# Slots with experts between two attentions: slot norm on rows, tail by expert groups, queries and residual inside an unrolled combine

## The edit

The slot norm: the slot output projection is also computed transposed, with 128 (slot, batch) pairs on partitions, into one bank that first receives the slots' bias by an identity matmul. Mean and variance then come from `bn_stats` and `bn_aggr` on VectorE, two `tensor_scalar` normalize, and two transposes bring the rows back to the feature layout. Gain and bias are applied in three slices, and the first expert group waits for its own slice only. The value bias, multiplied by the output projection, is folded into the slots' bias ahead of time. The product that picks the softmax sums moves into the dispatch step of the last batch.

The tail: each expert group is copied, transposed back, added, and turned into keys and values by itself, between the down projections. The combine: three query pairs are made before the experts, five in the combine's steps 0 to 4. The residual x1 enters the output bank by an identity matmul, the moments and the final scaling read PSUM, the output banks rotate over three, the probabilities' transposes use one bank where they used two, the key masks are built four batches at a time, and the steps are unrolled on ACT, POOL and DVE, which had run the middle ones in a loop.

```diff
@@ -40,6 +40,7 @@
 HT = H // RT
 KR = P // RT
 EARLY_B = 4
+EARLY_Q = 3
...
+
+def out_bank(t):
+
+    return 5 + t % 3
...
@@ -705,6 +718,10 @@
             steps(pe, step, 4, 2, 0, B + 2, between)
             steps(pe, dispatch, 4, 2, 2, B + 1)
 
+            pe.wait_ge(s_res, B)
+            pe.wait_ge(s_x1T, B)
+            mm(bank[0][:, 0:1], slot("d_Wo"), slot("d_bv"), start=True, stop=True).then_inc(e_pe, 1)
+
             pe.wait_ge(d_pick, 2)
             pe.wait_ge(d_pT, B)
             for c in range(2):
@@ -725,44 +742,38 @@
 
 
 
-            def queries(n):
-
-                wait(pe, c_q, n - 1)
+            def queries(n, b):
+
                 for k in range(2):
-                    final = mm(bank[2 + n % 2][:, k * N:(k + 1) * N], slot("c_Wq"), x1T_all[:, 2 * n + k, :], start=True,
+                    final = mm(bank[b][:, k * N:(k + 1) * N], slot("c_Wq"), x1T_all[:, 2 * n + k, :], start=True,
                                stop=True)
                 final.then_inc(c_qps, 1)
 
-            flat = "p s b -> p (s b)"
-            pe.wait_ge(s_res, B)
-            pe.wait_ge(s_x1T, B)
-            queries(0)
-            pe.wait_ge(d_o, 2)
-            mm(bank[0][:, 0:S * B], slot("d_Wo"), dOT[:, :, :].rearrange("p b s -> p s b"), start=True,
-               stop=True).then_inc(e_pe, 1)
-            queries(1)
-            pe.wait_ge(e_chain, 1)
-            mm(bank[1][:, 0:S * B], const("mean"), eo[:, :, :].rearrange(flat), start=True, stop=True).then_inc(e_pe, 1)
-            queries(2)
+            half = S // 2
             pe.wait_ge(e_chain, 3)
             for c in range(2):
-                final = mm(bank[1][:, c:c + 1], esq.rearrange(flat)[:, c * P:(c + 1) * P], const("mean")[:, 0:1],
-                           start=True, stop=True)
-            final.then_inc(e_pe, 1)
-            queries(3)
-            queries(4)
-            pe.wait_ge(e_chain, 5)
-            pe.wait_ge(e_zero, 1)
-            mm(bank[1][:, 0:S * B], ones_f[:, :], ediag.rearrange("p c n -> p (c n)"), start=True,
+                mm(bank[1][:, c * D:(c + 1) * D], slot_all[:, c * half:(c + 1) * half, :].rearrange("p s b -> p (s b)"),
+                   ident, start=(c == 0), stop=False)
+            pe.wait_ge(d_o, 1)
+            for c in range(2):
+                mm(bank[1][:, c * D:(c + 1) * D], dOT[:, c * half:(c + 1) * half, :].rearrange("p s b -> p (s b)"),
+                   slot("d_Wo"), start=False, stop=(c == 1)).then_inc(e_pe, 1)
+            mm(bank[0][:, 0:S * B], slot("d_Wo"), dOT[:, :, :].rearrange("p s b -> p (s b)"), start=True,
                stop=True).then_inc(e_pe, 1)
-            queries(5)
-            pe.wait_ge(e_chain, 7)
-            pe.wait_ge(c_q, 6)
+            queries(0, 2)
+            queries(1, 3)
+            pe.wait_ge(c_q, 1)
+            queries(2, 2)
+            for c in range(2):
+                pe.wait_ge(e_xn, c + 1)
+                nc.tensor.transpose(bank[6 + c][:, 0:P], exn[:, c, :], ident).then_inc(e_pe, 1)
+            pe.wait_ge(c_q, EARLY_Q)
             for p in range(2):
...
             def up(g):
 
+                pe.wait_ge(e_h, min(g, 2) + 1)
                 wait(pe, e_in, 2 * (g - 1))
                 for k, w0 in ((2, 0), (4, FF)):
                     for e in range(EG):
...
@@ -781,10 +792,13 @@
 
             def down(g):
                 pe.wait_ge(e_ugT, g + 1)
+                wait(pe, e_yc, g - 1)
+                if g == 0:
+                    pe.wait_ge(e_chain, 7)
                 for f in range(NFC):
                     for e in range(EG):
                         w0 = 2 * FF + f * P
-                        final = mm(bank[0][e * ROW:(e + 1) * ROW, g * D:(g + 1) * D],
+                        final = mm(bank[g % 2][e * ROW:(e + 1) * ROW, 0:D],
                                    eugT[:, g % 2, f * P + e * ROW:f * P + (e + 1) * ROW],
                                    exp_sb[:, g * EG + e, w0:w0 + P], start=(f == 0), stop=(f == NFC - 1))
...
-            for g in range(GROUPS):
-                down(g)
-                if g + 2 < GROUPS:
-                    flip(g + 2)
-
+            def turn(g):
+
+                pe.wait_ge(e_yc, g + 1)
+                wait(pe, e_o2, g - 1)
+                nc.tensor.transpose(bank[2 + g % 2][:, 0:P], eyr[:, g, :], ident).then_inc(e_pe, 1)
+
+            def keys_and_values(g):
+
+                pe.wait_ge(e_o2, g + 1)
+                cols = slice(g * EG * B, (g + 1) * EG * B)
+                rows = eo2[:, g * EG:(g + 1) * EG, :].rearrange("p s b -> p (s b)")
+                mm(bank[6][:, cols], slot("c_Wk"), rows, start=False, stop=(g == GROUPS - 1)).then_inc(e_pe, 1)
+                mm(bank[5][:, cols], slot("c_Wv"), rows, start=(g == 0), stop=(g == GROUPS - 1)).then_inc(e_pe, 1)
+
+            down(0)
+            flip(2)
+            down(1)
             pe.wait_ge(e_in, 2 * GROUPS)
-            queries(6)
-            pe.wait_ge(e_chain, 8)
-            for g in range(GROUPS):
-                final = nc.tensor.transpose(bank[1][:, g * P:(g + 1) * P], eyr[:, g, :], ident)
-            final.then_inc(e_pe, 1)
-            mm(bank[0][:, 0:S * B], ident, slot("c_bk").to_broadcast([P, S * B]), start=True, stop=False)
-            queries(7)
-            pe.wait_ge(e_chain, 9)
-            mm(bank[0][:, 0:S * B], slot("c_Wk"), eo2[:, :, :].rearrange("p s b -> p b s"), start=False,
-               stop=True).then_inc(e_pe, 1)
-            mm(bank[1][:, 0:S * B], slot("c_Wv"), eo2[:, :, :].rearrange("p s b -> p b s"), start=True,
-               stop=True).then_inc(e_pe, 1)
-            pe.wait_ge(c_q, PAIRS)
+            turn(0)
+            flip(3)
+            down(2)
+            mm(bank[6][:, 0:S * B], ident, slot("c_bk").to_broadcast([P, S * B]), start=True, stop=False)
+            turn(1)
+            keys_and_values(0)
+            down(3)
+            turn(2)
+            keys_and_values(1)
+            turn(3)
+            keys_and_values(2)
...
-                    if t in (0, EARLY_B):
-                        pe.wait_ge(c_kb, 1 + (t > 0))
+                    if t % EARLY_B == 0:
+                        pe.wait_ge(c_kb, t // EARLY_B + 1)
                     wait(pe, c_sub, t)
+                    pe.wait_ge(c_q, t // 2 + 1)
...
+                    if t + EARLY_Q < PAIRS:
+                        wait(pe, c_q, t + EARLY_Q)
+                        queries(t + EARLY_Q, 7)
                 if has(-3):
 
-                    _, pc = later(j, p, -3)
-                    pe.wait_ge(c_pT, t - 2)
-                    pe.wait_ge(c_vo, t - 2)
-                    wait(pe, c_res, t - 4)
+                    jc, pc = later(j, p, -3)
+                    wait(pe, c_y, t - 5)
+                    if t == 4:
+                        pe.wait_ge(c_kb, B // EARLY_B)
+                    if t == 5:
+                        pe.wait_ge(c_q, PAIRS)
+                    pe.wait_ge(l_x1[pc], 16 * (jc + 1))
                     for h in range(2):
-                        o = bank[6 + pc][:, h * D:(h + 1) * D]
+                        o = bank[out_bank(t - 3)][:, h * D:(h + 1) * D]
+                        mm(o, ident, x1_in[:, pc, h * D:(h + 1) * D], start=True, stop=False)
+                        mm(o, ones_bf[:, :], row_parts[:, ROW_C:ROW_C + D], start=False, stop=False)
+                        if h == 0:
+                            pe.wait_ge(c_pT, t - 2)
+                            pe.wait_ge(c_vo, t - 2)
                         for c in range(2):
-                            mm(o, cPT[:, pc, c, h * P:(h + 1) * P], vo[:, pc, c, :], start=(c == 0), stop=False)
-                        final = mm(o, ones_bf[:, :], row_parts[:, ROW_C:ROW_C + D], start=False, stop=True)
+                            final = mm(o, cPT[:, pc, c, h * P:(h + 1) * P], vo[:, pc, c, :], start=False, stop=(c == 1))
                     final.then_inc(c_ops, 1)
                 if has(-2):
 
                     pe.wait_ge(c_p, t - 1)
-                    wait(pe, c_pT, t - 3)
+                    wait(pe, c_pT, t - 2)
                     for c in range(2):
                         for h in range(2):
-                            final = nc.tensor.transpose(bank[4 + p][:, c * N + h * P:c * N + (h + 1) * P],
+                            final = nc.tensor.transpose(bank[4][:, c * N + h * P:c * N + (h + 1) * P],
                                                         cp[:, p, c, h, :], ident)
                     final.then_inc(c_tps, 1)
...
-            def q_out(n):
+            def q_out(n, b):
 
                 act.wait_ge(c_qps, n + 1)
-                nc.scalar.activation(x1T_all[:, 2 * n:2 * n + 2, :].rearrange("p a n -> p (a n)"), bank[2 + n % 2][:, :],
+                nc.scalar.activation(x1T_all[:, 2 * n:2 * n + 2, :].rearrange("p a n -> p (a n)"), bank[b][:, :],
                                      ACT.Identity, bias=slot("c_bq")).then_inc(c_q, 1)
 
-            for n in range(6):
-                q_out(n)
-
```

(246 more changed lines are left out.)

## The computation

```python
def layernorm(x, g=1, b=0, eps=1e-5):                  # over the last axis (128)
    return (x - mean(x)) / sqrt(var(x) + eps) * g + b
def mha(q, k, v, Wq, bq, Wk, bk, Wv, bv, Wo, bo):       # 16 heads of 8
    qh, kh, vh = heads(q @ Wq + bq), heads(k @ Wk + bk), heads(v @ Wv + bv)
    return join(softmax(qh @ kh.T / sqrt(8)) @ vh) @ Wo + bo

# x: 16 batches x 256 tokens x 128
x = layernorm(x + gated_toeplitz_mixer(x))              # FFT convolution, 384 channels
q = slot_query                                          # 16 slots x 128, the same for every batch
o = q + mha(q, x, x, *dispatch_weights)                 # 16 batches x 16 slots x 128
h = layernorm(o, ln_g[slot], ln_b[slot])                # one expert per slot
u = silu(h[slot] @ W1[slot] + b1[slot])                 # 128 -> 512
g = silu(h[slot] @ Wg[slot] + bg[slot])
o = o + (u * g) @ W2[slot] + b2[slot]                   # 512 -> 128
out = layernorm(x + mha(x, o, o, *combine_weights))     # each token attends to the 16 slots
```

## Baseline

| what | value |
|---|---|
| time, median of 3 (lowest, highest) | 304.73 us (303.23, 305.19) |
| profiled execution: its own time, span | 303.82 us, 302.0 us |
| mean granted TensorE clock | 0.978 |
| PE busy | 278.5 us (92%) |
| DVE busy | 238.0 us (79%) |
| ACT busy | 163.9 us (54%) |
| POOL busy | 173.1 us (57%) |
| one output matmul instruction of the combine, 128x128 (two make one fp32 product), PE L842 | mean 301 ns |
| one residual addition of the combine, 128x256, DVE L1484 | 0.42 us |

### One profiled run, no edit

How to read it: one execution, slowest core, us unless ns; L and a number is a source line. 1 busy time by engine, 2 the same in 40 slices (tenths; PEclk the granted TensorE clock), 3 DMA queues, 4 the chain that set the end, 5 groups by cost and what they waited for, 6 DMA issues and landing times. The chain is left out here.

```text
span 302.0 us, 7048 instructions
## 1 busy us (share of the span) xinstructions
PE 278.5 (92%) x2125; PEld 239.5 (79%) x2125; DVE 238.0 (79%) x602; ACT 163.9 (54%) x390; POOL 173.1 (57%) x234
## 2 busy tenths in 40 slices
PE   8898999999999999999999879999999679999981
PEld 7677999999999999999998768885637467777761
DVE  4769999999999899998886856774464578999961
ACT  2445454565654555655555576761466324776763
POOL 3346888888988888988888300000100434677683
PEclk9999999999999999999999999999999958999998
DMA  6885042344342345342241014532000001222231
GB/s 197 152 300 186 2 156 85 122 147 156 122 145 77 132 148 155 123 138 90 103 141 53 17 55 156 190 105 73 0 0 2 2 0 35 89 87 86 79 103 52
DMA packets 19884, 30.68 MB, mean 102 GB/s; under 512 B 2579, under 2 KB 16278, under 8 KB 19862
## 3 DMA queue, kind: packets, MB, share of 16 engines
q1 hardware_dynamic: 19142, 29.55, 30.7%
q10 hardware_dynamic: 720, 0.85, 0.8%
HBM read 26.19 MB, written 4.20 MB: 101 GB/s over the span
## 5 line engine op out<-in xcount | busy, mean ns | idle before, releaser
L1340 DVE TENSOR_TENSOR shared<-psum,A_i 128x384 f32<-128x384 f32 x64 | 32.5, 549 | 3.4 <-PE psum L573 2.8
L1137 POOL TENSOR_TENSOR shared<-shared 128x768 f32<-128x768 f32 x16 | 29.5, 1842 | 8.5 <-DVE shared L1340 8.5
L1131 POOL TENSOR_TENSOR shared<-shared 128x768 f32<-128x768 f32 x16 | 29.5, 1844 | 5.8 <-DVE shared L1299 5.2
L1340 DVE TENSOR_TENSOR shared<-psum,A_r 128x384 f32<-128x384 f32 x64 | 31.2, 549 | 0.3
L1139 POOL TENSOR_TENSOR shared<-shared 128x768 f32<-128x768 f32 x16 | 29.2, 1822 | 0.2
L638 PE MATMUL psum<-dft_i_sb,shared 128*128 128x128 f32 x192 | 25.4, 282 | 1.9 <-ACT shared L961 1.3
L627 PE MATMUL psum<-main_sb,shared 128*128 128x128 f32 x192 | 25.8, 279 | 1.1 <-POOL shared L1131 1.1
L1167 POOL TENSOR_TENSOR shared<-shared,crec 128x512 f32<-128x512 f32 x16 | 16.9, 1057 | 16.5 <-DVE crec L1490 16.5
L638 PEld LDWEIGHTS psum<-dft_i_sb,shared 128*128 128x128 f32 x192 | 22.6, 191 | 3.7 <-issue 2.4
L627 PEld LDWEIGHTS psum<-main_sb,shared 128*128 128x128 f32 x192 | 24.0, 191 | 1.7 <-POOL shared L1131 1.5
L961 ACT ACTIVATE shared<-psum,main_sb 128x256 f32<-128x256 f32 x48 | 19.2, 472 | 10.5 <-PE psum L616 10.5
(11 more groups left out here) (208 smaller groups left out, 807.0 us busy)
## 6 DMA issues: line engine op xcount, KB each, us to landing
exp_sb<-experts SPq DMA_DIRECT2D x16, 768.0 KB, 4.3
x_sb<-x SPq DMA_DIRECT2D x16, 128.0 KB, 2.0
x_scratch<-x_sb SPq DMA_DIRECT2D x16, 128.0 KB, 1.7
tokens_in<-x_scratch SPq DMA_DIRECT2D x16, 128.0 KB, 2.0
x_sb<-x_scratch SPq DMA_DIRECT2D x16, 128.0 KB, 2.0
out<-shared SPq DMA_DIRECT2D x16, 128.0 KB, 1.7
xT_sb<-xT SPq DMA_DIRECT2D x14, 128.0 KB, 2.3
shared<-bias SPq DMA_DIRECT2D x4, 256.0 KB, 2.7
```

What stands on the lines that cost most here:

```text
L1131: tt(g_sb[:, :, :, :].rearrange("p c h n -> p c (h n)"), y_sb[:, :, :, :].rearrange("p c h n -> p c (h n)"), u_sb[:, pb, :, :], ALU.mult). ...
L1137: tt(Y_r[:, :, :], rr[:, :, :], ii[:, :, :], ALU.subtract).then_inc(s_Y, 1)
L1340: last = tt(o[:, q, :], bank[b + q][:, 0:CH], a[:, q, :], ALU.mult)
```

## Measured

Faster: a run takes 0.64% less time than it did.

The changed kernel takes 303.55 us (median; 301.49 to 308.93), the kernel before 305.28 us (303.07 to 311.39) in runs beside it. The ratio is 0.9936, with a 95% interval of 0.9907 to 0.9965: 0.6% faster, about 2 us, where 5 us were forecast. The profiled execution took 305.33 us, its span is 303.5 us.

A forecast was written before the change was run, and what follows sets the result against it. The middle stage was taken as a latency-bound chain of short dependent steps, the combine as held by VectorE. 4.3 + 1.7 - 2 + 1 - 0.5 + 0.4, about 5 us off 304.7, gave 299.5 us, range 296 to 304.

The forecast's parts named there:

- The slot norm: From the division to the first expert matmul: 9.0 us becomes an estimated 5 us, gain 4 us.
- The tail: From the down projections' end to the masks of all keys: work leaves that path, gain about 1.7 us.
- the price of the five pairs in the combine: Combine steps 0 to 4: the first two fill PE's idle time; at steps 3 and 4 they cost about 2 us.
- The clock: Early combine, clock at 0.77: the query pairs' work may keep it from falling, 1 us counted back.
- The earlier pick product: Product that picks the softmax sums, moved into the last batch's dispatch step: gain 0.3 us.
- The exchange in the steady combine: Steady combine: PE becomes the limit, the step of about 3.1 us stays or grows by 0.1, cost 0 to 1 us.
- The end: Last step of the combine: it loses the addition, gain 0.4 us.
- The forecast's way to a slower kernel: Combine: PE saturates at 3.4 us a step, clock at half, near 308 us; slower by over 1% 0.08.

## Afterwards

### Why the prediction was wrong in size: the query pairs wait for their read-out

The forecast was 299.5 us, 1.7% under the kernel before; measured were 303.55 us, near the slow end of the stated range of 296 to 304, and a ratio of 0.9936, an outcome within 1% that had been given a chance of 0.19. The direction was right, the gain less than half of the forecast one. The main cause of the small gain is the order of the query pairs (the projected queries of two batches at a time, five of which now stand in the combine). The slot norm and the tail gained 5.1 us together, and 3.4 us of that went in the first six steps of the combine (steps 0 to 5, from one subtraction of the maxima to the next), which took 23.09 us after the change and 19.71 before.

The step that failed is the price of the five pairs in the combine. The forecast charged PE's work where outputs were due as well, 2 us, and took 1 us back for the clock: a net cost of 1 us. It had no wait of PE for a read-out. All five pairs go through one PSUM bank, and that closes a ring between two engines that run in program order. PE issues a pair right behind the scores, ahead of the outputs and the transposes. ScalarE reads the pair before it out only behind the copies and the exponential of its own step, and those hang on the transposes that PE has yet to do. The trace after shows PE standing 1.19 us three times for that read-out, and the three steps at 5.18, 5.18 and 4.31 us. With the same pairs issued at the end of the step, nothing else changed, no such wait of 1.19 us stood in them and they took 4.32, 4.32 and 3.26 us: 2.3 us less over the six steps, about the size of this step's miss (3.4 us for 1). The whole kernel then measured 0.9889 of the kernel before, whose interval of 0.9844 to 0.9934 overlaps that of 0.9936, so the 2.3 us rest on the steps. Work was part of it too: 4.32 us for a step with a pair against 3.06 for one without. Against an estimated 17.6 us for the six steps at full clock and without pairs (2.73, 2.73, 2.96 and three of 3.06 us), the pairs cost about 5.5 us, 3.2 for their work and 2.3 for their order, where 2 were forecast. And 0.7 us of the 3.4 stay when the five pairs are left out (20.39 us for 19.71); what makes these is open.

The Trainium skill, page "TensorE: Matmul & The Clock Gate", section "Step-by-step: what each phase is for", says that only weight loads are pulled ahead and that "The MATMULs themselves stay in program order". By that rule the outputs of the step can't pass the waiting pair, and this case agrees: the outputs of steps 3 and 4 come behind the pair that waited 1.19 us, and moving the pair in the program took the wait away.

The clock was right in direction and too small in size. The forecast gave 1 us back for the busier PE. Before the change the granted clock was 0.77 from 238 to 244 us and 0.50 in the next six, after it 1.00 in both, and 0.50 is 1.2 GHz, 1.00 is 2.4. Both kernels without pairs in the combine fell to half again: with all eight ahead of the experts 0.52 over 8.5 us, with five left out 0.50 over 8 us. All three with the pairs there held it: the changed kernel, the one with the pairs at the end of the step and the one without the residual products. What the fall costs, about 2.8 us, is an estimate: 20.39 us for the six steps with the pairs left out, less the 17.6 above. PE had been busy 0.72 us of the 3 us before it fell. The Trainium skill, page "TensorE: Matmul & The Clock Gate", section "Part 1: The HAM clock gate (the "warmup" mystery)", says that the default state is throttled and activity releases it; the kernel before agrees, whose clock rose from 0.50 to 0.88 and 1.00 in the windows behind 250 us, after PE had been busy 5.83 of 6 us.

The slot norm, now computed with 128 (slot, batch) rows on partitions, was forecast at 4 us of gain and measured 3.57: 8.98 us from the division to the first expert matmul became 5.41, and it was 5.4 us again in the three variants that kept three pairs there. In the changed kernel the first expert matmul waits last, 0.63 us, for the read-out of the third pair.

The tail, now done expert group by expert group, was forecast at 1.7 us and measured 1.56, 20.21 to 18.65 us, as described: only the last group's copy, transpose, addition and products stand behind its down projection, and a quarter of the key masks.

The earlier pick product was forecast at 0.3 us and gave nothing that shows. From the last reciprocal of the dispatch to the division it took 6.13 us before and 6.42 after, and from 6.25 to 6.69 in the four variants, all of them with the product moved.

The exchange in the steady combine (the residual added by identity products on PE and no longer on VectorE) was forecast rightly in kind and a little too dear. VectorE's addition of 0.42 us went, PE became full (10.00 of 10 us, from 8.76), and the mean step went from 3.11 to 3.06 us in place of 3.1 to 3.2: 0.5 us gained over nine steps where the sum had 0.5 us of cost. The two identity products were put at 0.5 us from a mean of 301 ns for one instruction, but they are four instructions, so that figure doesn't give 0.5; with the residual products left out the step took 2.75 us, 0.31 less. VectorE's relief was spent on PE. The forecast's way to a slower kernel, sixteen steps at 3.4 us with the clock at half, did not come.

The end was forecast to gain 0.4 us from the missing addition and lost 0.2. Behind the last output product it did gain, 5.46 us for 5.91. But from subtraction 15 to the end of that product it took 9.33 us for 8.68: the last outputs follow each other every 2.95 us, with the residual products in them, where they came 3.00 and 2.75 us apart.

A move of the pairs ahead of the experts is no way out: that kernel measured 0.9989 of the kernel before, as the stage ahead of the experts grew by 4.8 us and the clock fell as well.

### What to carry to other kernels

When work is moved into a pipelined loop, write down for each engine what stands ahead of the moved work, and ahead of its read-out, in program order. A product that waits for the read-out of the one before belongs behind the work that this read-out's engine is itself waiting for. Filling an idle stretch of the matrix engine can pay through the clock behind it: here each of the three kernels that left the stretch idle ran the next 8 us or more at half clock, at a price estimated at 2.8 us in one of them. And moving an operation off a full engine pays only until the engine that takes it is full: here PE needed 2.75 us a step without the residual products and 3.06 with them, so VectorE's 0.42 us bought 0.05 us.

### What was not expected of the hardware

The clock fell in a stretch with no long gap. Timeline of PE in the kernel before:

```profile
240.50 0.72 PE L828 MATMUL psum<-exp_sb,x1T_all 64*128 64x128 f32 x8 [2.18 <-DVE shared L1475]
243.22 1.22 PE L828 MATMUL psum<-exp_sb,x1T_all 64*128 64x128 f32 x8 [2.01 <-DVE shared L1475]
```

PE was idle 2.2 us and 2.0 us around a score product of 0.72 us, and the window from 238 to 244 us shows 0.77, the next 0.50. The same eight score instructions took 0.72 us ahead of the fall and 1.22 behind it. With pairs of about 1 us in these gaps the clock stayed at 1.00.

Upstream, the same instructions of the dispatch took up to 4 us longer from one execution to another. Between the maxima of batches 5 and 6 lay 2.5 us in the kernel before and with the five pairs left out, and 3.7, 4.7, 5.9 and 6.4 us in the other four. The last store of the normed tokens took 1.7 us to land in the first two and 2.9, 3.9, 3.7 and 4.1 us in these four. The token loads wait for that store and PE for the loads, so idle time that the profile puts down to issue can be a wait for a transfer. The store doesn't explain all of it: in the last two the granted clock was also 0.83 from 180 to 190 us. Why one store lands late in one execution and not in another is open. The difference is as large as the effect measured, and hides it where spans are compared in place of stages.
